# Moving the weight-piece loads at the start of a merged convolution and feed-forward stage

**Trace summary.** How to read it: one execution, slowest core, us unless ns; L and a number is a source line. 1 busy time by engine, 2 the same in 40 slices (tenths; PEclk the granted TensorE clock), 3 DMA queues, 4 the chain that set the end, 5 groups by cost and what they waited for, 6 DMA issues and landing times. The chain is left out here.

```text
span 1059.6 us, 20436 instructions
## 1 busy us (share of the span) xinstructions
PE 938.1 (89%) x7237; PEld 655.1 (62%) x7237; DVE 767.8 (72%) x1445; ACT 619.0 (58%) x1741; POOL 456.3 (43%) x808
## 2 busy tenths in 40 slices
PE   0886899999999999977778899999999999999995
PEld 0754677767777777754434566666666666666663
DVE  7986888888979797987746466756575675657554
ACT  0767789998998998997567663322322232332131
POOL 0014323232323232333347655758566575856420
PEclk9998899999999999998888999999999999999998
DMA  9697646665676767662079845534454553454000
GB/s 363 187 178 162 108 68 133 116 134 114 135 162 120 142 119 175 125 155 68 19 219 266 224 112 130 135 100 116 120 130 110 125 138 93 118 127 116 20 13 28
DMA packets 67095, 138.35 MB, mean 131 GB/s; under 512 B 4817, under 2 KB 37649, under 8 KB 61617
## 3 DMA queue, kind: packets, MB, share of 16 engines
q1 hardware_dynamic: 66992, 137.04, 55.0%
HBM read 103.38 MB, written 16.86 MB: 113 GB/s over the span
## 5 line engine op out<-in xcount | busy, mean ns | idle before, releaser
L666 ACT ACTIVATE probs<-ps_s,neg_bias 128x256 f32<-128x256 f32 x512 | 236.8, 483 | 41.1 <-DVE neg_bias L900 40.0
L196 PE MATMUL ps_s<-w_qkv,stack_room 128*128 128x512 f16 (+3 forms) x1536 | 230.7, 303 | 12.2 <-DVE gated L1507 12.1
L196 PEld LDWEIGHTS ps_s<-w_qkv,stack_room 128*128 128x128 f16 x1536 | 144.1, 99 | 101.9 <-issue 8.6
L216 POOL TENSOR_TENSOR stack_room<-stack_room 128x1024 f16<-128x1024 f32 (+1 forms) x66 | 141.2, 2145 | 143.6 <-ACT stack_room L212 117.8
L893 DVE TENSOR_REDUCE row_max<-ps_s 128x4 f32<-128x1024 f32 x128 | 156.2, 1221 | 59.4 <-PE ps_s L453 58.4
L1341 PE MATMUL ps_h<-y_hi,w_qkv 128*128 128x256 f16 x704 | 158.4, 273 | 0.0
L1341 PE MATMUL ps_h<-y_lo,w_qkv 128*128 128x256 f16 x704 | 158.4, 273 | 0.0
L476 PE MATMUL ps_p<-x_halves,w_qkv 128*128 128x256 f16 x1344 | 156.8, 273 | 1.4 <-DVE qk L906 1.4
L476 PEld LDWEIGHTS ps_p<-x_halves,w_qkv 128*128 128x128 f16 x1344 | 131.9, 98 | 17.1 <-DVE qk L906 1.9
L1544 DVE SCALAR_TENSOR_TENSOR g<-h,ffn_scal,ps_h 128x256 f32<-128x256 f32 x88 | 41.9, 476 | 133.4 <-ACT h L1411 133.4
L1411 ACT ACTIVATE h<-ps_h 128x256 f32<-128x256 f32 x88 | 33.6, 382 | 148.0 <-PE ps_h L1341 148.0
(11 more groups left out here) (210 smaller groups left out, 1577.3 us busy)
## 6 DMA issues: line engine op xcount, KB each, us to landing
stack_room<-qk SPq DMA_DIRECT2D x90, 256.0 KB, 6.2
x_halves<-in_ctx_gate SPq DMA_DIRECT2D x16, 1024.0 KB, 9.4
xT<-in_ctx_gate SPq DMA_DIRECT2D x16, 1024.0 KB, 7.2
w_chunk<-in_wffn SPq DMA_DIRECT2D x8, 1056.0 KB, 12.4
toeplitz<-filt_halves_dram SPq DMA_DIRECT2D x8, 1024.0 KB
w_qkv<-toeplitz SPq DMA_DIRECT2D x32, 256.0 KB, 4.7
late_pieces<-in_wpieces SPq DMA_DIRECT2D x7, 768.0 KB, 7.6
y1T<-in_wproj SPq DMA_DIRECT2D x5, 1024.0 KB, 15.3
```

The lines of the kernel that those rows point to most:

```text
L196: ins = pe.matmul(t["ps_s"][:, n % 2, mb * P:D], x[:, h % 2, cols].rearrange("p g i j -> p (g i j)"), t["toep"][:, h % TOEP_SLOTS, half, 0 ...
L216: return pool.tensor_tensor(t["prod_lo"][:, h % 2, at], t["prod"][:, h % 2, at], t["prod_hi"][:, h % 2, at], ALU.subtract)
L666: ins = act.activation(probs[:, slot % 4, w, s, :], ps_s[:, 2 * (slot % 2) + w, s, :], ACT.Exp, bias=neg_bias[:, slot % 2, w, s:s + 1], sc ...
```

**Old kernel.**

| | before |
| --- | --- |
| median of 3 runs | 1063.89 us |
| profiled execution, time | 1061.45 us |
| profiled execution, span | 1059.6 us |
| mean granted TensorE clock | 0.973 |
| TensorE (PE) busy | 938.1 us, 89% |
| VectorE (DVE) busy | 767.8 us, 72% |
| ScalarE (ACT) busy | 619.0 us, 58% |
| GpSimd (POOL) busy | 456.3 us, 43% |
| HBM traffic over the span | 113 GB/s |

**Reference program.**

```python
x = _layernorm(x + attn(x))                       # two softmax maps, attn1 - lam * attn2, 16 heads
# convolution: kv = v[i] * x2[j], causal long filter over 512 positions by FFT
y = irfft(rfft(kv, n=1024) * k_f)[..., :512] + kv * skip
x = _layernorm(x + einsum('bhijl,bhil->bhjl', y, x1))
# feed-forward: each weight is rounded to -s, 0 or s, with s = mean(|w|)
q = clip(round(w / s), -1, 1) * s
x = _layernorm(x + (silu(x @ w1q.T) * (x @ w3q.T)) @ w2q.T)
```

**Modification.** The buffers of the second and third piece are used from attention's last step on: those two pieces are loaded into the part of w_qkv where the ternary chunks 7 to 10 will stand, behind the first piece, which was loaded there already. The two loads at the head of the merged stage are gone. The eight later pieces go out at units 4, 7, 10 and so on to 25 instead of units 1, 4, 7 to 22. The fifth and sixth no longer wait for a buffer, since their two buffers are unused until then.

```diff
@@ attention, first_loads (last step)
                 sp.wait_ge(chunk_summed, B * 3)
-                sp.dma_start(t["first_pieces"], d["wpieces"][0]).then_inc(t["piece_loaded"][0], 16)
+                for c in range(PIECE_SLOTS):
+                    sp.dma_start(t["first_pieces"][c], d["wpieces"][c]).then_inc(t["piece_loaded"][c], 16)
@@ constants
+PIECE_AT = (4, 7, 10, 13, 16, 19, 22, 25)
@@ convolution_feed_forward
-        pieces = lambda c: late_pieces[:, c % PIECE_SLOTS - 1, :] if c % PIECE_SLOTS else first_pieces
+        pieces = lambda c: first_pieces[c] if c < PIECE_SLOTS else late_pieces[:, c % PIECE_SLOTS - 1, :] if c % PIECE_SLOTS else first_pieces[0]
@@ its SyncE queue
             def load_pieces(c):
-                wait(sp, ternary_done, 3 * (c - PIECE_SLOTS) + 3)
+                if c == PIECE_SLOTS or c >= 2 * PIECE_SLOTS:
+                    sp.wait_ge(ternary_done, 3 * (c - PIECE_SLOTS) + 3)
                 sp.dma_start(pieces(c), d["wpieces"][c]).then_inc(piece_loaded[c % PIECE_SLOTS], 16)
 
             load_rows(0)
-            for c in range(1, PIECE_SLOTS):
-                load_pieces(c)
@@ its step
-                if n % 3 == 1 and PIECE_SLOTS <= n // 3 + PIECE_SLOTS < HC:
-                    load_pieces(n // 3 + PIECE_SLOTS)
+                if n in PIECE_AT:
+                    load_pieces(PIECE_SLOTS + PIECE_AT.index(n))
@@ build
-        t["first_pieces"] = t["w_chunk"][:].rearrange("p k n -> p (k n)")[:, 0:3 * D]
+        t["first_pieces"] = [t["w_chunk"][:].rearrange("p k n -> p (k n)")[:, 0:3 * D]] + [
+            flat[:, (7 + 2 * k) * 3 * D:(9 + 2 * k) * 3 * D].bitcast(F32) for k in range(2)]
```

**After the run.** About level: a run takes 0.43% less time than it did.

The changed kernel takes 1058.74 us (median of 7 runs, 1057.43 to 1060.28) where the kernel before takes 1063.26 us in the same session (7 runs). The ratio is 0.9957, with a 95% interval of 0.9948 to 0.9967: 4.5 us less. The profiled execution has a time of 1057.43 us and a span of 1055.6 us.

The account below looks back on a forecast made before the run. The prediction took the merged stage's opening, not TensorE, to bound the kernel. Gate rows landing 8 us earlier, of which 7 us count, gave 1063.9 - 7 = 1057 us, range 1051 to 1063.

Parts of the forecast that it names:

- the opening counts alone: Merged stage: TensorE is full later, so only time won in the opening counts, and nothing later can give it back.
- The gate rows land 8 us earlier: Filter 2's gate rows, opening: issued at about 540.5, 5.5 us earlier, landing in some 10 us instead of 12.5.
- these 8 us, less one for GpSimd and ScalarE, would be won: Opening, from the first stop on: 7 of the 8 us are kept, as piece loads, GpSimd and ScalarE also matter.
- the term for GpSimd and ScalarE: Behind the first stop: they also pace the units and piece loads share the engines, so 7 of 8 us are taken.
- By traffic, 1.57 MB at 264 GB/s is 6 us: Opening: a second estimate of the gain, moved load traffic at the second stretch's DMA rate, 6 us.
- The way in which it could have been slower: Later filters: back-to-back fourth and fifth pieces delay gate rows and pieces; 3 us at three filters, 1066 us; slower: 0.04.
- attention loses little: Attention, where the two pieces now load: little changes, as it waits for none of these loads and DMA queues are nearly idle.

**Why the prediction was right in its direction and took the gain 2.5 us too large.**

The forecast was 7 us less; 4.5 were measured. Gates, VectorE's products of a convolution unit with its gate rows, are counted from 0, four for each filter; gate 8 is the first of filter 2.

**The main cause.** The kernel is 4.5 us faster because, at the start of the merged stage, two weight pieces (1.5 MB) no longer stand ahead of the stage's first loads, and because the queue that issues all loads is no longer held for a weight buffer ahead of the gate rows. Both parts are needed for the whole gain. With the two pieces loaded in attention alone the kernel took 0.9976 of the time before, with the later pieces' loads put later alone 1.0012, and both together 0.9957. With the later places alone, the 1 MB of gate rows went out at 539.9 us instead of 546.0 and took 17.5 us to land instead of 12.5, because the 1.5 MB was ahead of it. With both it went out at 539.2 and landed in 11.1 us.

The Trainium skill, DMA: Bandwidth & Descriptors, section "Queues, rings and completion order", says that each DMA engine consumes the descriptors of one ring in the order in which they were queued. The trace agrees: the same transfer took 17.5 us with two pieces issued ahead of it, 11.1 us with two pieces issued right behind it, and 9.5 us where no piece was loaded in the merged stage.

**That the opening counts alone** was right. TensorE is full from about 608 us before and 600 us after; the lead of the profiled execution was 4.3 us some 10 us later and 4.0 us at the end.

**The gate rows land 8 us earlier** was right, with its terms somewhat different: the issue came 6.9 us earlier for 5.5 (gate 3, which frees the buffer, was itself 1.5 us earlier, by no load of the change), the landing took 11.1 us for some 10 (12.5 before). They landed at 550.3 for 558.5.

**That these 8 us, less one for GpSimd and ScalarE, would be won** was the step that failed: the term for GpSimd and ScalarE was priced at 1 us, and 3.5 of the 8 us were lost. Gate 8, which had waited for the rows, moved by 5.0 us, not 8, and no longer waited for any load: the units ahead of it had become the limit. Gate 4 was 4.6 us earlier, but gate 5 not at all. The 12 matmuls of its unit, which follow the first skip product (two matmuls on an input, gate_in, and a skip matrix that GpSimd makes), ended 2.05 us later than before: GpSimd finished the skip product's input 0.37 us later (542.56 for 542.19 us), TensorE, which had come 1.5 us earlier, idled 2.68 us for it instead of 0.82, and then ran between 544 and 547 us at a granted clock of 0.54 (2.4 GHz is 1, so near the 1.2 GHz level), where the matmuls took 3.23 us instead of 1.79. So most of the 2.05 us is the clock behind the stop, not GpSimd's own lateness. Behind the second skip product the same matmuls took 3.40 us instead of 1.79. The lead fell to 2.8 us at gates 20 to 23, and rose again to 4.3 us as the kernel before stops once more for gate rows, at 607 us, and the changed one doesn't. Of the 4.3 us, 0.6 was there at the stage's first gate.

That GpSimd's work helps to pace the opening after the change is shown: with its low products of five filters cut to a quarter of their columns, the changed kernel's ratio went from 0.9957 to 0.9919, some 4 us. That this is what ate the 3.5 us isn't shown, as no run makes the same cut in the kernel before.

**By traffic, 1.57 MB at 264 GB/s is 6 us** was the wrong support for the right sign. With the other 6.3 MB of pieces left out too, the ratio was 0.9962, the same as with them. That run was made with the 1.5 MB already moved. What the 1.5 MB cost ahead of loads that were waited for shows in the landing of the gate rows, 17.5 us behind it and 11.1 us without it.

**Why GpSimd was later.** Before, VectorE waited for its columns (the loaded input of its product) while GpSimd made the skip matrix, which took 0.62 us. With the columns early, VectorE's product runs at the same time: the skip matrix took 1.59 us, and VectorE's product beside GpSimd's next operation, gate_in, 2.27 us for 1.22. In the six traces the first skip matrix took 0.61 and 0.62 us where VectorE waited for columns (before, and with the later places alone), and 1.58 to 1.67 us in the four others. The Trainium skill, SBUF — State Buffer, section "SBUF: two separate sides", says that the two engines share a pair of ports under an exclusive lock, which a VectorE operation with two SBUF inputs takes against a GpSimd operation that reads SBUF. The trace agrees with either one waiting for the other, as these two spans show; no run here removes VectorE's product alone, so how much of the lost 3.5 us goes back to the lock, and how much to other GpSimd work and to the clock, stays open.

**The way in which it could have been slower** (the fourth and fifth piece, issued back to back, push the gate rows of later filters behind their users) didn't happen: after the change VectorE shows no wait for a DMA between 528 and 640 us. With the later piece loads moved and the two early ones left at the head of the stage VectorE did wait for gate rows, 2.49 us and 2.79 us.

**That attention loses little** fits the profiled executions: from the issue of the first gate rows to the merged stage's first gate it takes 65.9 us after and 65.6 before. 0.3 us is less than the runs scatter. The DMA engines were less idle there than the prediction had it, though: their busy share was 0.43 between 470 and 500 us before (0.53 after), and only between 500 and 530 us did it fall to 0.05 (0.07 after).

**What to carry to other kernels.**

A load that is late may be late twice, in the queue that issues it and in the DMA queue behind larger transfers; freeing one of the two can bring nothing (here 1.0012) while both bring 4.5 us. When a load lands 8 us earlier, look at what the units ahead of its user will wait for by then, and count only up to there (here gate 8 came 5.0 us earlier). A DMA share of 1.00 is no proof that traffic is the limit: here 6.3 MB less changed nothing, and some 14 us less GpSimd work (ten products at 0.7 instead of 2.1 us) brought some 4 us.

**What the runs showed of the hardware that was not expected.**

A short stop of TensorE can cost time behind it too, but not every one does. After the change it idled 2.68 us and then ran about 3 us at a granted clock of 0.54, which made 12 matmuls 1.44 us longer. Before the change an idle time of 0.82 us at the same place left the clock at 1.00 and the 12 matmuls at 1.79 us. The length of the stop alone doesn't decide: in the trace of the changed kernel 2.17 us idle were followed by 3.40 us for the 12 matmuls, and 2.70 us idle, at the third skip product, by 1.79 us. What does decide stays open.

Overlapping VectorE and GpSimd work stretched both: a 128x128 operation of GpSimd from 0.62 to 1.59 us, a 128x1024 product of VectorE from 1.22 to 2.27 us. The skip matrix showed it in each of the four traces in which the two ran at the same time, and in neither of the two others.
